# A 128x128 clear with its own wait after each of 142 indirect DMAs that GpSimd issues

## The chip, the cores and the metric

The kernel runs on one core of a Trainium2 chip. The metric is the device time of one execution in microseconds (us); lower is better.

## What is computed

The input x is 4096 tokens (16 sequences of 256) of 128 features. Two blocks with residuals follow each other:

```
x = x + attn_stack(layernorm(x))      # 8 layers: linear attention with 16 heads,
                                      # layernorm, 128 -> 512 -> 128 feed-forward, layernorm; a last layernorm
x = x + moe(layernorm(x))
# moe: xn = layernorm(x) * gamma + beta
#      probs = softmax(xn @ router.T / 1.5); w, idx = top_k(probs, 2) of 8 experts
#      y_e = silu(xn @ W1[e]) @ W2[e];  out = sum over the two chosen experts of w * y_e, plus its input x
```

## The kernel before

Each engine has a program of its own, written out by hand, and the engines meet through semaphores. The tokens are eight "halves" u of 512 tokens, each of four tiles t of 128 tokens. The first three quarters of the time are the eight attention layers. The change touches nothing there. It lies in the last stage, the mixture of experts, which works so:

- The halves form four pairs p, two halves each. For a pair, VectorE computes the two chosen experts of each token and the row of an HBM buffer `xs` to which the token goes, once for each of its two choices k; rows of one expert lie together. ScalarE writes the normalised rows to send into `xrow`.
- GpSimd sends them. `scatter(u, k)` (L782) first waits for the slots (`slot_done`, L786) and the rows (`xrow_done`, L787), then issues four indirect DMAs `xs<-xrow` (L790), one for each tile of 128 rows of 520 bytes. There are 16 calls, so 64 such DMAs.
- The rows of `xs` are taken in 78 blocks b of 128 rows that belong to one expert. Pair 0 gives blocks 0 to 8, pair 1 blocks 9 to 38, pair 2 blocks 39 to 47, pair 3 blocks 48 to 77. Before the first block of each pair SyncE waits in `load_block` until every scatter of that pair has landed (`sent`). It loads a block (`xblk<-xs`) and its expert's first weights, up to eight blocks ahead.
- TensorE flips a block (L1815), multiplies it up (L1825) and down (L1842). ScalarE makes the features (L1025) and the silu (L1019). VectorE's `block_result(b)` (L1480, L1481) copies the row numbers to `y_row` and scales the result into one of YB = 22 result slots.
- GpSimd's `send_block(b)` (L794) waits for the result (`y_done`, L796) and issues one indirect DMA `ys<-...,y_row` (L797) from that slot to the HBM buffer `ys`: 78 such DMAs. It has a bound on its row numbers, unlike the scatters. VectorE waits for the landing of block b-22 before it writes block b's result.
- GpSimd also works out small reciprocal roots: `stack_inv(u)` (L704, L705), `sum_inv(p)` (L711 to L714), `keep_inv(p)` (L777 to L780), `inv_std2` (L602 to L607). A helper `link(ins)` lets an instruction raise GpSimd's own semaphore `p_step` and makes GpSimd wait for that count before it goes on.
- When all results of blocks up to 77 have landed (`y_sent`), SyncE loads the last four halves from `ys` (L469), VectorE adds them (L1488, L1489), and SyncE stores the output (L476). The first four halves are loaded earlier, behind the loads of blocks 72 to 75.

GpSimd's program of this stage is one fixed order (a star is both k, 8 DMAs): `scatter(0,*)`, `sum_inv(1)`, `scatter(1,*)`, `scatter(2,*)`, `stack_inv(4)`, `stack_inv(5)`, `scatter(3,*)`, `inv_std2`, `sum_inv(2)`, `inv_std2`, and then the loop over the 78 blocks, which has the other scatters and roots ahead of some sends:

```
            for b in range(N_BLOCKS):
                if b == 8:
                    for u in (4, 5): scatter(u, 0); scatter(u, 1)      # shortened
                elif b == 14: stack_inv(6); stack_inv(7)
                elif b == 22: sum_inv(3)
                elif b == 33:
                    for u in (6, 7): scatter(u, 0); scatter(u, 1)
                elif b in (50, 53, 56, 59): keep_inv((b - 50) // 3)
                send_block(b)
```

On VectorE the order is fixed too: at block 10 it works out the slots of pair 2 (`weights(2)`, to L1434), at block 22 it waits for `stack_inv(6)`'s result (L1254), at block 34 it works out the slots of pair 3. `scaled_qkv`, a 128x384 buffer, was last used in the layers.

Of the kernel before, what the change touches and what calls it, by code (L numbers as in the profile page):

```python
# [27 lines left out]
P = 128  # L28
# [78 lines left out]
def build(nc, x, rows, cols, wqkv, wo, w1, w2, router, out):  # L107
    ctx = ExitStack()
    with ctx:
        def sb(name, shape, dt=F32):  # L110
            return ctx.enter_context(nc.sbuf_tensor(name, shape, dt))
# [31 lines left out]
        scaled_qkv = sb("scaled_qkv", [P, QKV])  # L143
# [94 lines left out]
        start_of = [sb(f"start_of{p}", [1, STAGE[p]], I32) for p in range(PAIRS)]  # L238
        token_row = sb("token_row", [P, 2, HALVES * T], I32)
        pad = sb("pad", [P, 1, XW])  # L240
        xblk = [sb(f"xblk{k}", [P, XW]) for k in range(RING)]
        y_row = sb("y_row", [P, YB], I32)

# [13 lines left out]
        def y_slot(k):  # L257

            if k < 2 * T:
                return kt[k // T][:, k % T, :]  # L260
            if k < 4 * T:
                return hid[(k // T) % 2][:, 1, (k % T) * P:(k % T + 1) * P]
            return res_f[(k // T) % 2][:, k % T, :]
# [75 lines left out]
        def _(sp):  # L339
# [77 lines left out]
            def load_entries(b):  # L417

                p = STAGE_OF[b]
                at = b - FIRST[p]  # L420
                n = min(ENTRIES, STAGE[p] - at)
                if at == 0:
                    sp.wait_ge(table_done, p + 1)
                for table_of, values, most_of in ((expert_of, experts, EXPERTS - 1), (start_of, starts, XROWS - P)):
                    _, got = nc.values_load_multi_w_load_instructions(
                        table_of[p][0:1, at:at + n], [mybir.EngineType.SP], min_val=0, max_val=most_of)
                    values.update(zip(range(b, b + n), got))
# [64 lines left out]
        def _(pool):  # L492
            g = nc.gpsimd
# [115 lines left out]
            def inv_std1(l, s, h):  # L609
                inv_std(h, mv1_done, var1_done, pow1_done, rstd1_done, upto(l, s, h), x1_done, upto(l, s - 1, h))  # L610
# [83 lines left out]
            def link(ins):  # L694

                steps[0] += 1
                ins.then_inc(p_step, 1)
                pool.wait_ge(p_step, steps[0])
# [76 lines left out]
            def keep_inv(p):  # L775
# [3 lines left out]
                g.tensor_tensor(g_shift[p][:, :], g_std[p][:, :], g_neg[p][:, :], ALU.mult)  # L779
                g.tensor_scalar(g_one[p][:, :], g_std[p][:, :], 1.0, 1.0, ALU.mult, ALU.add).then_inc(fin_ready, 1)  # L780

            def scatter(u, k):  # L782

                if u == 0 and k == 0:
                    pool.wait_ge(filled, 16 * FILLS)
                pool.wait_ge(slot_done, u // 2 + 1)  # L786
                pool.wait_ge(xrow_done, u + 1)  # L787
                for t in range(T):
                    at = (u % 2) * T + t
                    g.indirect_dma_start(  # L790
                        out=xs, out_offset=bass.IndirectOffsetOnAxis(ap=slot_i[u // 2][:, k, at:at + 1], axis=0),
                        in_=xrow[u % XROW][:, k, t, :], in_offset=None).then_inc(sent[u % XROW], 16)

            def send_block(b):  # L794

                pool.wait_ge(y_done, b + 1)  # L796
                g.indirect_dma_start(  # L797
                    out=ys, out_offset=bass.IndirectOffsetOnAxis(ap=y_row[:, b % YB:b % YB + 1], axis=0),
                    in_=y_slot(b % YB), in_offset=None,
                    bounds_check=2 * TOKENS - 1, oob_is_err=False).then_inc(y_sent[b % YB], 16)  # L800

            inv_std1(LAST, 3, 0)
            inv_std1(LAST, 3, 1)
# [4 lines left out]
            inv_std2(LAST, 2, 0)  # L808
            inv_std2(LAST, 2, 1)
            scatter(0, 0)  # L810
            scatter(0, 1)
            sum_inv(1)
            scatter(1, 0)
            scatter(1, 1)
            scatter(2, 0)
# [8 lines left out]
            for b in range(N_BLOCKS):  # L824
                if b == 8:
                    for u in (4, 5):
                        scatter(u, 0)
                        scatter(u, 1)
                elif b == 14:
                    stack_inv(6)  # L830
                    stack_inv(7)
                elif b == 22:
                    sum_inv(3)
                elif b == 33:
                    for u in (6, 7):
                        scatter(u, 0)
                        scatter(u, 1)
                elif b in (50, 53, 56, 59):
                    keep_inv((b - 50) // 3)
                send_block(b)  # L840
# [1076 lines left out]
```

## Time and profile before

| | us |
|---|---|
| median of 3 runs | 1147.17 |
| lowest, highest | 1145.62, 1148.52 |
| the profiled execution's own time | 1146.27 |
| its span in the trace | 1144.5 |
| TensorE busy | 1023.7 (89%) |
| VectorE busy | 796.7 (70%) |
| ScalarE busy | 841.6 (74%) |
| GpSimd busy | 798.1 (70%) |

The profile is one execution. Its rows give busy time by engine and by source line, what ended an engine's idle time, and the chain of work that ended last. POOL is GpSimd, DVE VectorE, ACT ScalarE, PE TensorE, SP SyncE; a "q" behind a name is that engine's sequencer, which fetches, waits and issues. "issue" as a releaser means that the engine waited for nothing that the profile shows. A DMA that GpSimd issues is shown as an instruction of GpSimd (DMA_INDIRECT): the time in which GpSimd prepares the transfer, not that of the transfer.

### The profile page before, as it was taken

The page shows a single profiled execution, that of the slowest core. Times are in us where ns is not written, and L with a number is a line of the kernel's source. Part 1 is how long each engine was busy: PE and PEld are TensorE (multiplying, and loading weights), DVE is VectorE, ACT ScalarE, POOL GpSimd, SP SyncE. Part 2 cuts the span into 40 slices and gives each one's busy share as a digit, 9 for nine tenths or more (in the row PEclk, how much of TensorE's full clock was granted, in tenths as well). Part 3 has the DMA queues.
Part 4 walks back from the last instruction along what each step waited for, and adds up shares of the span by engine and source line. Part 5 has one row for each costly group of instructions (what it writes and reads, how often), then busy time and mean ns, then how long its engine had stood idle before and what let it go on. Part 6 is the DMA issues. An engine that isn't in the chain of part 4 may idle for free.

```text
span 1144.5 us, 26779 instructions
## 1 busy us (share of the span) xinstructions
PE 1023.7 (89%) x7766; PEld 959.2 (84%) x7766; DVE 796.7 (70%) x2770; ACT 841.6 (74%) x1621; POOL 798.1 (70%) x1207
## 2 busy tenths in 40 slices
PE   5899999999999999999799999999998838988992
PEld 4798898999888989989798989899998738987992
DVE  6867777787767878877577777777789965453124
ACT  6777787788867888888688887878886736654572
POOL 5958777667665767676567666766767777776772
PEclk9999999999999999999999999999999859989997
DMA  4100100070024002500520052006000345754684
GB/s 130 47 1 15 38 28 2 15 161 10 2 67 111 11 1 67 111 9 15 102 63 10 15 103 69 2 15 132 24 2 1 89 136 175 196 152 141 209 248 155
DMA packets 85180, 82.50 MB, mean 72 GB/s; under 512 B 6779, under 2 KB 65791, under 8 KB 85024
## 3 DMA queue, kind: packets, MB, share of 16 engines
q1 hardware_dynamic: 80480, 72.18, 24.3%
q0 software_dynamic: 4544, 8.47, 2.1%
q8 instruction: 70, 1.15, 0.4%
q14 instruction: 86, 0.70, 0.2%
HBM read 45.15 MB, written 29.44 MB: 65 GB/s over the span
## 4 chain that ended last, share of the span: by engine, by line
PE 40%; DVE 25%; issue 14%; POOL 9%; ACT 6%; DMA 3%; SPq 3%; DVEq 0%; POOLq 0%; ACTq 0%
PE ps L1676 10%; PE ps L1610 6%; DVE stat L1082 5%; PE ps L1616 4%; PE ps L1642 4%; PE ps L1842 3%; PE ps L1825 3%; ACT s L899 3%; DVE kt L1115 3%; PE ps L1566 2%; PE ps L1565 2%; PE ps L1564 2%; DVE kv L1126 2%; DVE x_lo L1163 2%; DVE mv L1086 2%
## 5 line engine op out<-in xcount | busy, mean ns | idle before, releaser
L899 ACT ACTIVATE s<-s,shift,rstd 128x128 f32<-128x128 f32 x512 | 210.3, 482 | 62.7 <-POOL shift L607 62.4
L1676 PE MATMUL ps<-this_w,hid 128*128 128x128 f32 x2048 | 247.1, 277 | 2.0 <-issue 1.9
L1676 PEld LDWEIGHTS ps<-this_w,hid 128*128 128x128 f32 x2048 | 238.7, 193 | 2.7 <-issue 2.6
L882 ACT ACTIVATE hid<-ps,col 128x512 f32<-128x512 f32 x256 | 157.0, 685 | 9.5 <-PE ps L1566 9.2
L605 POOL TENSOR_TENSOR rstd<-var,neg_half 128x4 f32<-128x4 f32 x136 | 144.1, 1060 | 20.9 <-POOL var L603 17.6
L644 POOL TENSOR_TENSOR res_a<-s,row 128x512 f32<-128x512 f32 x60 | 76.9, 1282 | 78.4 <-ACT s L899 78.4
L1564 PE MATMUL ps<-x_hi,this_w 128*128 128x512 f32 x256 | 110.4, 431 | 3.0 <-DVE x_lo L1163 3.0
L1082 DVE BATCH_NORM_STATS2 stat<-s 128x6 f32<-128x128 f32 x512 | 110.2, 276 | 0.3 <-issue 0.3
L602 POOL TENSOR_SCALAR shift<-mv 128x4 f32<-128x4 f32 x136 | 29.0, 214 | 116.2 <-DVE mv L1086 115.2
L1566 PE MATMUL ps<-x_hi,this_w 128*128 128x512 f32 x256 | 102.2, 399 | 0.0
L1565 PE MATMUL ps<-x_lo,this_w 128*128 128x512 f32 x256 | 102.0, 398 | 0.0
L632 POOL TENSOR_TENSOR res_f<-res_f,row 128x512 f32<-128x512 f32 x64 | 92.6, 1447 | 10.7 <-POOL res_f L630 9.4
L1842 PE MATMUL ps<-heads,hid 128*128 x624 | 87.2, 284 | 8.7 <-DVE kt L1481 4.9
L1616 PE MATMUL ps<-ident,s 128*128 128x128 f32 x480 | 75.0, 280 | 20.0 <-ACT s L899 20.0
L1610 PE MATMUL ps<-kv,heads 128*128 128x144 f32 x512 | 73.0, 297 | 17.8 <-DVE x_lo L1163 15.4
L1842 PEld LDWEIGHTS ps<-heads,hid 128*128 128x128 f32 x624 | 78.9, 198 | 10.8 <-issue 10.3
L1480 DVE COPY y_row<-xblk 128x1 int32<-128x1 int32 x78 | 12.0, 153 | 108.5 <-PE ps L1842 104.5
L1610 PEld LDWEIGHTS ps<-kv,heads 128*128 128x128 f32 x512 | 66.7, 195 | 22.9 <-issue 20.5
L630 POOL TENSOR_TENSOR res_f<-s,row 128x512 f32<-128x512 f32 x64 | 82.3, 1286 | 4.0 <-DVE s L1175 1.7
L1175 DVE TENSOR_TENSOR s<-ps,res_f 128x512 f32<-128x512 f32 x64 | 43.8, 686 | 57.3 <-PE ps L1676 57.2
L790 POOL DMA_INDIRECT xs<-xrow,slot_i x64 | 63.1, 987 | 25.6 <-issue 18.2
L1025 ACT ACTIVATE eq<-ps,col 128x128 f32<-128x128 f32 x78 | 35.6, 456 | 60.2 <-PE ps L1815 60.1
(217 smaller groups left out, 2790.0 us busy)
## 6 DMA issues: line engine op xcount, KB each, us to landing
xs<-pad SPq DMA_DIRECT2D x6, 2925.0 KB, 16.9
res_a<-w SPq DMA_DIRECT2D x39, 256.0 KB
xblk<-xs SPq DMA_DIRECT2D x78, 65.0 KB
raw_w<-w SPq DMA_DIRECT2D x18, 256.0 KB, 7.0
row<-rows SPq DMA_DIRECT2D x9, 512.0 KB, 4.9
this_w<-next_w SPq DMA_DIRECT2D x8, 512.0 KB, 3.5
this_qkv<-next_qkv SPq DMA_DIRECT2D x7, 384.0 KB, 2.6
scaled_w<-w SPq DMA_DIRECT2D x10, 256.0 KB
```

Source lines behind the costliest of these rows:

```text
L605: g.tensor_tensor(rstd[i][:, :], var[i][:, :], neg_half[:, :], ALU.pow).then_inc(pow_sem, 1)
L632: g.tensor_tensor(res_f[h][:, :, :], res_f[h][:, :, :], rows_of(R_B1, lw), ALU.add).then_inc(resf_done, 1)
L882: a.activation(hid[h][:, c, :], ps(3 + h + c), ACT.Gelu, bias=col[:, bass.ds(lw * FF + (C_C1 + c), 1)]).then_inc(hid_done, 1)
L899: ins = a.activation(dst[:, t, :], src[:, t, :], ACT.Identity, bias=shift[i][:, t:t + 1], scale=rstd[i][:, t:t + 1])
L1082: ins = d.bn_stats(stat[i][:, t, :], src[:, t, :])
L1564: t_.matmul(out_, a_hi, b_hi, start=True, stop=False)
L1565: t_.matmul(out_, a_hi, b_lo, start=False, stop=False)
L1566: return t_.matmul(out_, a_lo, b_hi, start=False, stop=True)
L1610: ins = t_.matmul(bank[h][:, t // 2, (t % 2) * KVW:(t % 2 + 1) * KVW], qt[h][:, t * P:(t + 1) * P], kv[h][:, t // 2, :], start=True, stop= ...
L1616: ins = t_.transpose(ps(b)[:, t * P:(t + 1) * P], src[:, t, :], ident[:, :])
L1676: ins = t_.matmul(ps(3 if h == 0 else 6)[:, t * P:(t + 1) * P], hid[h][:, c, t * P:(t + 1) * P], this_w2[:, c, :], start=c == 0, stop=c == ...
L1842: ins = t_.matmul(ps(6 + b % 2)[:, 0:P], hid[b % 2][:, 0, c * P:(c + 1) * P], w2_all[:, bass.ds(expert, 1), c, :], start=c == 0, stop=c == ...
```

## The change

After each indirect DMA in `scatter` and in `send_block` GpSimd clears the first 128 columns of `scaled_qkv`, and through `link` waits for that clear to end before it goes on.

```
+            def pause():
+
+                link(g.memset(scaled_qkv[:, 0:P], 0.0))
+
             def scatter(u, k):
...
                         in_=xrow[u % XROW][:, k, t, :], in_offset=None).then_inc(sent[u % XROW], 16)
+                    pause()
...
             def send_block(b):
...
                     bounds_check=2 * TOKENS - 1, oob_is_err=False).then_inc(y_sent[b % YB], 16)
+                pause()
```

`link` stands above both and is unchanged:

```
            def link(ins):
                steps[0] += 1
                ins.then_inc(p_step, 1)
                pool.wait_ge(p_step, steps[0])
```

## Rows read from the trace of the kernel before

**Rows 1.** Groups of GpSimd, 906 to 1129 us: count, busy us, mean ns, idle before, releasers.
```profile
L790 POOL DMA_INDIRECT xs<-xrow,slot_i x64 | 63.1, 987 | 25.6 <-issue 18.2 <-DVE xrow L1434 5.9 <-DVE res_f L1481 1.2
L797 POOL DMA_INDIRECT ys<-kt,y_row x32 | 31.6, 987 | 11.6 <-issue 8.2 <-DVE kt L1481 2.8 <-ACT xrow L1000 0.3
L797 POOL DMA_INDIRECT ys<-hid,y_row x28 | 29.0, 1037 | 11.5 <-issue 8.0 <-DVE hid L1481 3.2 <-DVE res_f L1481 0.3
L797 POOL DMA_INDIRECT ys<-res_f,y_row x18 | 17.7, 982 | 5.5 <-issue 5.2 <-DVE kt L1481 0.3
```

**Rows 2.** Chain that ended last, 984 to 1004 us: start, us, what.
```profile
985.27 0.30 issue
985.57 0.96 POOL xs L790
...
999.63 0.98 POOL ys L797
1000.61 0.07 issue
...
1000.96 1.05 POOL f_std L705
...
1002.04 1.15 DVE res_a L1254 x4
```

**Rows 3.** Timeline of GpSimd: start, us, instruction, idle before it and its releaser.
```profile
906.70 1.22 POOL L790 DMA_INDIRECT xs<-xrow,slot_i  x1 [1.03 <-issue]
...
972.77 0.96 POOL L790 DMA_INDIRECT xs<-xrow,slot_i  x1 [2.08 <-DVE xrow L1434]
...
1034.63 0.96 POOL L790 DMA_INDIRECT xs<-xrow,slot_i  x1 [3.83 <-DVE xrow L1434]
...
1118.16 0.97 POOL L797 DMA_INDIRECT ys<-kt,y_row  x1 [1.64 <-DVE kt L1481]
1121.46 0.97 POOL L797 DMA_INDIRECT ys<-hid,y_row  x1 [2.33 <-DVE hid L1481]
1123.36 1.40 POOL L797 DMA_INDIRECT ys<-hid,y_row  x1 [0.92 <-DVE hid L1481]
1125.37 1.40 POOL L797 DMA_INDIRECT ys<-hid,y_row  x1 [0.62 <-issue]
1127.08 1.34 POOL L797 DMA_INDIRECT ys<-hid,y_row  x1 [0.30 <-issue]
```

**Rows 4.** The one clear of 128x128: duration ns min/median/max, start, shape.
```profile
L495 POOL MEMSET ident<- x1: 205/205/205, 0.8 to 0.8; 128x128 f32 x1
```

**Rows 5.** The timeline of GpSimd around a long root and send 14.
```profile
1002.52 1.01 POOL L705 TENSOR_TENSOR f_std<-f_var,neg_half 128x4 f32<-128x4 f32 x1
1003.71 1.07 POOL L797 DMA_INDIRECT ys<-hid,y_row  x1 [0.18 <-issue]
```

**Rows 6.** The same timeline around `sum_inv(3)` and send 22.
```profile
1014.47 1.67 POOL L713 TENSOR_TENSOR n_std<-n_var,half 128x8 f32<-128x8 f32 x1
1016.21 0.20 POOL L714 TENSOR_TENSOR n_shift<-n_std,g_neg 128x8 f32<-128x8 f32 x1
1016.93 1.09 POOL L797 DMA_INDIRECT ys<-kt,y_row  x1 [0.51 <-issue]
```

**Rows 7.** L797's sequencer instructions, 1117 to 1118.5: count, ns, first and last start.
```profile
L797 POOLq MOVE  x1: 29/29/29, 1117.4 to 1117.4; - x1
```

**Rows 8.** The same, 959.5 to 965.4 us.
```profile
L797 POOLq MOVE  x8: 29/29/41, 959.8 to 963.6; - x8
```

**Rows 9.** L787's sequencer instructions, 972 to 973 us, in the same columns.
```profile
L787 POOLq EVENT_SEMAPHORE  x1: 17/17/17, 972.5 to 972.5; - x1
```

**Rows 10.** Timeline of VectorE: what released the DMAs at 972.77 and 1118.16.
```profile
972.34 0.16 DVE L1434 TENSOR_TENSOR xrow<-ex,total 128x4 f32<-128x4 f32 x1
...
1117.05 0.34 DVE L1481 TENSOR_SCALAR kt<-ps,xblk 128x128 f32<-128x128 f32 x1
```

**Rows 11.** Chain that ended last: TensorE's first block of pair 3.
```profile
1064.08 0.90 PE ps L1825 x8
```

More of the change, by code:

```diff
@@ L780, in keep_inv, with pause @@
                 g.tensor_scalar(g_one[p][:, :], g_std[p][:, :], 1.0, 1.0, ALU.mult, ALU.add).then_inc(fin_ready, 1)
+            def pause():
+                link(g.memset(scaled_qkv[:, 0:P], 0.0))
             def scatter(u, k):
@@ L792, in scatter @@
                         in_=xrow[u % XROW][:, k, t, :], in_offset=None).then_inc(sent[u % XROW], 16)
+                    pause()
             def send_block(b):
@@ L800, in send_block @@
                     bounds_check=2 * TOKENS - 1, oob_is_err=False).then_inc(y_sent[b % YB], 16)
+                pause()
             inv_std1(LAST, 3, 0)
```

## Prediction

> **What bounds the kernel now.** I read the page's busy times first (the table above): TensorE has 89%, GpSimd 70%. That average is over two different stages, and the change lies only in the second. So I went on to GpSimd's groups between its first scatter (906.7 us) and its last send (1128.4 us) [rows 1, 3]. The 142 indirect DMAs take 63.1+31.6+29.0+17.7 = 141.4 us there, and the idle time just before them is 25.6+11.6+11.5+5.5 = 54.2 us. The reader is to see what that idle time is made of: 18.2+8.2+8.0+5.2 = 39.6 us has the releaser "issue", a fixed 0.30 us between two DMAs and nothing that another engine could shorten. Less than 15 us is a wait for VectorE. With the small roots between them, GpSimd is taken for nearly all of the 221.7 us. In steady state a DMA costs 0.96+0.30 = 1.26 us (scatter) or 0.98+0.30 = 1.28 us (send) [rows 2].
>
> The chain of waits says whether that matters. From 984.3 to 1002.0 us it runs through GpSimd alone: scatters, sends, then the root L705, which VectorE needs at block 22 (L1254) [rows 2]. At the start it runs through the first 16 scatters, and it ends through the last send at 1127.08 [rows 3]. Between 1004 and 1034 us, and from 1064.08 us on for most of pair 3, the chain is TensorE's blocks [rows 11], but GpSimd is only just behind: it waits for VectorE 2.08 us before the scatters of pair 2, 3.83 us before those of pair 3, and in total some 5 us at the last sends [rows 3]. These three places are all the slack that GpSimd has. What it gets beyond them lengthens the kernel.
>
> **The change.** It adds 142 clears, each with a wait that holds GpSimd's whole queue: what stands behind each is the next scatter or send, and behind those the roots for VectorE and ScalarE. Nothing is removed. No other engine gets work. I count by what comes after a pause in GpSimd's order: 61 times a scatter DMA, 71 times a send, 9 times a small root (after scatters of u=0, 2, 3, and sends 13, 21, 49, 52, 55, 58), and once nothing. 61+71+9+1 = 142.
>
> The clear itself: the trace has one of the same shape, 0.205 us [rows 4]. A compute instruction starts 0.07 us after a DMA's end ("issue" at 1000.61) [rows 2]; between nothing and that I take 0.05 us. A DMA right behind a compute instruction also takes longer, 1.07 and 1.09 us instead of 0.96 to 0.98 [rows 5, 6]; I take 1.09.
>
> What is left is the time from the clear's end to the next DMA, and it decides the case. No row shows a DMA behind a wait for a clear, so it is bounded by near rows:
> - Lower, 0.18 us: send 14 starts 0.18 us after a long root that it needn't wait for [rows 5].
> - Scatter released late: the sequencer's wait of L787 ends at 972.5, the DMA starts at 972.77 [rows 3, 9]; VectorE's L1434 ended at 972.34+0.16 = 972.50 [rows 10]. That is 0.27 us. The DMA had been made ready behind the wait.
> - Send released late: the sequencer's MOVE of L797 (it stands between the wait for `y_done` and the DMA and carries the bound) is at 1117.4, the DMA at 1118.16 [rows 3, 7]. VectorE had ended at 1117.05+0.34 = 1117.39 [rows 10], so 0.77 us. And for GpSimd's own wait: L713 ends at 1014.47+1.67 = 1016.14, which frees L714 and the MOVE behind it; send 22 starts at 1016.93, 0.79 us after [rows 6].
> - Upper, 1.03 us: the very first scatter after what released it [rows 3]. Several waits stand ahead of it, so I keep it as the end of what can be and not as a usual case.
>
> In the kernel before this is hidden. The 8 MOVEs between 959.8 and 963.6 us are 0.54 us apart while DMAs in a row are 1.28 us apart [rows 2, 8]: the sequencer runs ahead. The pause takes that lead away, because the MOVE may not pass the wait for the clear. I therefore take 0.27 us for a scatter (no MOVE, its wait can sit in front of a finished DMA) and 0.79 us for a send.
>
> - Scatter behind a pause: 0.05+0.205+0.27+1.09 = 1.61 us, against 1.265: +0.35. Times 61: +21.
> - Send behind a pause: 0.05+0.205+0.79+1.09 = 2.13 us, against 1.28: +0.85. Times 71: +60.5.
> - Root behind a pause: +0.25. Times 9: +2.3.
> - Sum: +83.8 us of GpSimd's time.
>
> From this goes the slack. Before the scatters of pair 2, 2.08-0.30 = 1.8; before pair 3's, 3.83-0.30 = 3.5; before the last sends (1.64+2.33+0.92+0.62) - 4x0.30 = 4.3 [rows 3]. Each is used up if what GpSimd waited for moves less than GpSimd. Pair 2's slots come after block 10, which hangs on the landing of the 32nd scatter; from there GpSimd has 8 sends, about +6 us, more than 1.8. Pair 3's slots hang on L705's end at 1003.5 [rows 5] (the scatter at 1034.63 is 31 us later); GpSimd has 19 sends in between, +16 us, more than 3.5. At the end TensorE's 30 blocks of pair 3 take about 2.1 us each, some 62 us from 1064.08 to just before the last send [rows 3, 11], while 45 sends of 2.13 us and four `keep_inv` (each some 2.5 us, by L713 and L714 of like work) take 106 us from the last scatter on [rows 6]: GpSimd ends last by far, and the 22 result slots only make TensorE wait. The last three DMAs took 1.40, 1.40 and 1.34 instead of 1.09 beside VectorE's adds; these adds are over by then, -0.9. What follows the last send (1127.08 to 1144.5) stays.
>
> 83.8-1.8-3.5-4.3-0.9 = +73.3 us. Profiled execution: 1146.27+73.3 = 1219.6. The median of the runs is 0.9 above that execution, inside its spread of 2.9, so I forecast 1220.
>
> One rule of the Trainium skill speaks against the high price of the sends. "Perfetto Trace Analysis", section on the SWDGE DMA instruction, has the sequencer push an instruction into a hardware wait queue and go on to fetch and decode the next, while the semaphore wait is done in the queue. By that every DMA would be ready behind its wait, sends too; the scatter's 0.27 us agrees [rows 3, 9], the send's 0.77 us does not [rows 7]. The sum by it is the first rival.
>
> **The rivals.**
> 1. *Sends resume like scatters* (the sequencer makes them ready behind the wait). Then 132x0.35+2.3 = +48.5, less the same 10.5 of slack: +38, 1184. For it: MOVE and DMA run ahead when nothing waits [rows 8]. Against: the late send at 0.77 us [rows 7]. This is the case that the Trainium skill's page would give.
> 2. *Scatters resume like sends*: a DMA behind its own wait isn't prepared, and the 972.77 row is short only because a separate sequencer wait stood ahead of it. Then 132x0.85+2.3-10.5 = +104, 1250. For it: `p_step` would be waited for by the DMA itself, which that row doesn't show; the first scatter took 1.03 us to start [rows 3].
> 3. *The clear fits in the 0.30 us gap*, with no lead lost: 0.05+0.205+0.18-0.30 = +0.14 each, times 132, +2.3, -10.5: +10, 1157. Against: `link` waits.
> 4. *Not slower at all.* The 1.26 us of a DMA could be back-pressure: GpSimd fills a queue that drains at that rate, and a pause is then taken out of the next DMA's time. This decides if the DMAs after an idle time are much shorter than those in a row, by the 0.5 us or more that a pause costs. Then the time is 1146, or a little less if transfers then land sooner. Against: after 2.08 and 3.83 us of idle a DMA still took 0.96 us [rows 3].
> 5. *The clears aren't there or are no cost because GpSimd has room* (70% busy on the page): 1147. The rows of the tail exclude it but for the 10 us above.
>
> **How the numbers follow.** Forecast 1220: 0.50. Rival 1: 0.20. Rival 2: 0.20. Rival 3: 0.05. Rivals 4 and 5 together: 0.04. The last 0.01 is the upper bound for all DMAs (1.03 us: some +135). The range takes in rivals 1 and 2 with a few us for a clear of 0.17 to 0.25 us (142 of them: 5 us): 1179 to 1256. A measurement of this kernel can tell about 0.3% (3.4 us) from no change. Slower by over 0.3%: 0.96; within: 0.03; faster: 0.01.
>
> **What would show it.** In the changed kernel's trace: 142 clears of about 0.2 us on GpSimd. A scatter every 1.6 us and a send every 2.1 us; the MOVE of a send after the clear's end and the DMA 0.74 us behind it. The waits of L790 for L1434 gone. The chain in the last 240 us is GpSimd's; TensorE's busy time unchanged but thinner. The time before 906 us unchanged. The prediction is wrong if the send starts within 0.3 us of the clear's end, if the scatter needs 0.8 us, or if a DMA behind a clear takes back 0.96 us (132x0.12 = 16 us less).

## The result and the profile after

The changed kernel takes 1202.88 us (median of 8 runs, 1200.32 to 1203.70) against 1146.75 us (8 runs): ratio 1.0487, 95% interval 1.0476 to 1.0499, 56 us slower. The forecast was 1220 us with a range of 1179 to 1256. The direction and the mechanism came out; the size was 17 us too large, and one term of the sum, the length of a transfer behind a clear, was 16 us too large. The time by itself would not have decided the case: the first rival (1184 us) is 19 us off, the forecast 17. What decides is the trace.

The profiled execution has a span of 1200.4 us, 55.9 us over that of before. First, where in time the 55.9 us lie. The windows cut each kernel at its first scatter and its last send; the columns are window, length, busy time (and instructions) of PE, PEld, DVE, ACT, POOL, granted TensorE clock, DMA share and rate. The kernel before:

```profile
0.00:906.00 906.00, 843.25 (x6183) 783.98 (x6184) 691.86 (x2290) 718.31 (x1370) 632.59 (x1021) 0.98 0.19 46
906.00:1127.00 221.00, 180.46 (x1586) 175.23 (x1584) 97.44 (x472) 123.30 (x252) 164.16 (x185) 0.92 0.56 167
1127.00:1144.50 17.50, 0.00 (x0) 0.00 (x0) 7.40 (x11) 0.00 (x0) 1.34 (x1) 0.57 0.68 221
```

The changed kernel:

```profile
0.00:907.00 907.00, 842.78 (x6184) 782.96 (x6185) 691.69 (x2290) 717.95 (x1370) 632.50 (x1021) 0.99 0.19 46
907.00:1184.00 277.00, 179.49 (x1585) 174.58 (x1583) 99.40 (x473) 123.75 (x252) 195.35 (x327) 0.84 0.45 134
1184.00:1200.40 16.40, 0.00 (x0) 0.00 (x0) 5.54 (x8) 0.00 (x0) 0.77 (x2) 0.50 0.72 224
```

All of it lies between the first scatter and the last send: 221 us became 277. TensorE's busy time there is the same, 180.46 and 179.49 us, so the lower granted clock (0.84 against 0.92, a mean over a stretch in which TensorE is idle for longer) isn't the cause. GpSimd's grew by 31 us only. The other 25 us must be time in which GpSimd is not shown as busy, and that is the part of a pause that the clear's own duration doesn't tell.

GpSimd's groups in that stretch, to be held against [rows 1]:

```profile
L795 POOL DMA_INDIRECT xs<-xrow,slot_i x64 | 64.0, 1000 | 18.7 <-POOL scaled_qkv L785 16.9 <-issue 1.7
L785 POOL MEMSET scaled_qkv<- 128x128 f32 x142 | 31.6, 223 | 0.1
L803 POOL DMA_INDIRECT ys<-kt,y_row x32 | 31.6, 988 | 26.1 <-POOL scaled_qkv L785 19.4 <-issue 5.6 <-DVE hid L1488 1.1
L803 POOL DMA_INDIRECT ys<-hid,y_row x28 | 27.7, 991 | 20.2 <-POOL scaled_qkv L785 17.9 <-issue 2.3
L803 POOL DMA_INDIRECT ys<-res_f,y_row x18 | 17.7, 982 | 13.9 <-POOL scaled_qkv L785 9.3 <-DVE kt L1488 4.6
```

Two things are to be seen. The transfers themselves got no longer (141.0 us for all 142, 141.4 before). The idle time before scatters fell, from 25.6 to 18.7 us, since the waits for VectorE's L1434 (5.9 us in [rows 1]) are gone, while that before sends rose from 28.6 to 60.2 us.

The two rhythms stand in the timeline of GpSimd: scatters at the start, sends near the end (start, us, instruction, idle before and its releaser).

```profile
909.33 0.96 POOL L795 DMA_INDIRECT xs<-xrow,slot_i  x1 [0.28 <-POOL scaled_qkv L785]
910.30 0.22 POOL L785 MEMSET scaled_qkv<- 128x128 f32 x1
910.79 0.96 POOL L795 DMA_INDIRECT xs<-xrow,slot_i  x1 [0.28 <-POOL scaled_qkv L785]
...
1161.67 0.97 POOL L803 DMA_INDIRECT ys<-kt,y_row  x1 [0.77 <-POOL scaled_qkv L785]
1162.63 0.23 POOL L785 MEMSET scaled_qkv<- 128x128 f32 x1
1163.63 0.97 POOL L803 DMA_INDIRECT ys<-kt,y_row  x1 [0.77 <-POOL scaled_qkv L785]
```

A scatter comes every 1.46 us (1.26 before), a send every 1.96 to 1.97 us (1.28 before). The clear takes 0.22 to 0.23 us in both; the next scatter starts 0.28 us after it, the next send 0.77 us after it. The send's MOVE, which before ran several sends ahead [rows 8], now stands between the clear and its own send (line L803's instructions, 1161 to 1164.7 us):

```profile
L803 POOL DMA_INDIRECT ys<-kt,y_row x2: 972/972/972, 1161.7 to 1163.6; - x2
L803 POOLq MOVE  x1: 29/29/29, 1162.9 to 1162.9; - x1
```

The clear ended at 1162.86, the MOVE is at 1162.9, the transfer at 1163.63.

VectorE pays for it where it needs a root of GpSimd. One of its waits from 906 us on (what waited, for what, us in total, times, longest): before, then after.

```profile
DVE res_a L1254 <- POOL f_std L705: 6.4, 1, 6.4
```

```profile
DVE res_a L1261 <- POOL f_std L706: 19.7, 1, 19.7
```

### The profile page after: what moved, and what is told of

Its sections match the earlier page's. It is cut to its first block, busy times and chain, and to the rows that moved or that the text cites. A ratio compares the mean times of both kernels' runs of the same rounds, so it can differ in the third digit from the quotient of the medians.

```text
span 1200.4 us, 26997 instructions
## 1 busy us (share of the span) xinstructions
PE 1022.3 (85%) x7766; PEld 957.5 (80%) x7766; DVE 796.6 (66%) x2770; ACT 841.7 (70%) x1621; POOL 828.6 (69%) x1349
## 4 chain that ended last, share of the span: by engine, by line
PE 33%; DVE 22%; POOL 21%; issue 17%; ACT 5%; DMA 1%; POOLq 1%; SPq 0%; DVEq 0%; ACTq 0%
PE ps L1683 10%; POOL ys L803 6%; POOL xs L795 5%; PE ps L1617 5%; DVE stat L1089 5%; PE ps L1623 3%; PE ps L1649 3%; PE ps L1571 3%; PE ps L1573 3%; PE ps L1572 3%; POOL scaled_qkv L785 3%; ACT s L906 3%; DVE kt L1122 3%; DVE x_lo L1170 2%; DVE kv L1133 2%
## 5 line engine op out<-in xcount | busy, mean ns | idle before, releaser
L606 POOL TENSOR_TENSOR rstd<-var,neg_half 128x4 f32<-128x4 f32 x136 | 144.1, 1060 | 20.9 <-POOL var L604 17.6
L1617 PE MATMUL ps<-kv,heads 128*128 128x144 f32 x512 | 71.8, 293 | 18.7 <-DVE x_lo L1170 15.5
L1623 PEld LDWEIGHTS ps<-ident,s 128*128 128x128 f32 x480 | 56.2, 142 | 29.7 <-ACT s L906 24.6
```

Of the source, the lines that this page charges most:

```text
L606: g.tensor_tensor(rstd[i][:, :], var[i][:, :], neg_half[:, :], ALU.pow).then_inc(pow_sem, 1)
L1617: ins = t_.matmul(bank[h][:, t // 2, (t % 2) * KVW:(t % 2 + 1) * KVW], qt[h][:, t * P:(t + 1) * P], kv[h][:, t // 2, :], start=True, stop= ...
L1623: ins = t_.transpose(ps(b)[:, t * P:(t + 1) * P], src[:, t, :], ident[:, :])
```

## The experiments

All gains and losses below are against the kernel before in the same call: (ratio - 1) x 1146.75 us. The change itself is +55.8 by that measure. The theory ("lost lead"): GpSimd bounds the last stage, and a pause costs its clear plus the time in which the next transfer is made ready, which the sequencer's lead had hidden; that time is short for a scatter and long for a send, on account of the send's MOVE. The rivals: the clear itself is the price; every pause costs the same; or sends are slow for another reason (VectorE's results, their target).

### One half of the change each

```
 # scatter_only: no pause() in send_block
 # send_only: no pause() in scatter
```

> The pause stands after the 64 scatter transfers alone. Theory of the lost lead (a pause costs the clear plus the time in which the sequencer makes the next transfer ready, and that is short for a scatter, long for a send): a scatter every 1.46 us as in the changed kernel, +0.20 each on 61 of them, +0.3 on three roots, 13 us; 1.8 us of slack before pair 2's scatters goes off: +11, 1158 us. Rival (every pause has the same price, whatever follows it): 64/142 of the change's 56 us, +25, 1172 us.

Measured: 1160.55 us, ratio 1.0081 (1.0055 to 1.0108), +9.3 us.

> The pause stands after the 78 sends alone. Lost lead: a send every 1.97 us, +0.69 on those 71 that a send or a scatter follows behind a pause, some 50 us, less all of the slack of 10: +41, 1188 us. Rival (same price for every pause): 78/142 of 56, +31, 1178 us.

Measured: 1190.63 us, ratio 1.0342 (1.0325 to 1.0359), +39.2 us.

64 pauses cost 9 us and 78 pauses cost 39. The same price for every pause (25 and 31 us) is out by both. The two sum to 48.5, not to 55.8. In send_only the slack is used up. In scatter_only nearly all of it is still there, as GpSimd's waits show (line, what it waited for, us in total, times, longest):

```profile
POOL xs L795 <- POOL scaled_qkv L785: 16.4, 59, 0.3
POOL xs L795 <- DVE xrow L1440: 6.7, 2, 4.1
```

6.7 us of waiting for VectorE's slots (5.9 before): pauses on the scatters alone delay VectorE's blocks as much as they delay GpSimd at those places. From the first scatter's start to the last send's, the profiled executions take 220.4 us (before), 232.7 (scatter_only), 261.3 (send_only) and 276.0 (changed): +12.3 and +40.9 make 53.2 of the 55.6 us, and 0.7 us of slack that both halves use up is part of the rest. The larger part of the shortfall in the medians is scatter_only's own spread: its six runs lie between 1154.73 and 1164.36 us, the profiled one at 1163.15. Why they spread so wide is open.

### The clears without the wait, and the wait without the clears

```
 # lagged: three parts of the buffer in turn, each clear waits for the third before it
-                link(g.memset(scaled_qkv[:, 0:P], 0.0))
+                n = clears[0]
+                if n >= 3:
+                    pool.wait_ge(p_step, counts[n - 3])
+                g.memset(scaled_qkv[:, n % 3 * P:n % 3 * P + P], 0.0).then_inc(p_step, 1)
+                steps[0] += 1
...                                                          (clears and counts are kept up)
 # wait_only: GpSimd's own end of each indirect transfer raises p_step
+                    steps[0] += 1
...                                                          (in scatter and in send_block)
-                        in_=xrow[u % XROW][:, k, t, :], in_offset=None).then_inc(sent[u % XROW], 16)
-                    pause()
+                        in_=xrow[u % XROW][:, k, t, :], in_offset=None,
+                        engine_sem=p_step).then_inc(sent[u % XROW], 16)
+                    pool.wait_ge(p_step, steps[0])
```

> All 142 clears stay, but go in turn to three parts of the retired buffer, and each waits only for the clear three before it, so that the sequencer keeps a lead. Lost lead: a transfer every 1.37 us (0.97, the clear 0.22, 0.18 to the next), for sends and scatters alike, +0.1 each, 15 us less part of the slack: 1153 to 1158 us. Rival (the clears themselves cost, by their time on GpSimd or by the port that it shares with VectorE): as the changed kernel, 1203 us.

Measured: 1154.52 us, ratio 1.0035 (1.0019 to 1.0050), +4.0 us. In its timeline:

```profile
1014.63 0.97 POOL L811 DMA_INDIRECT ys<-res_f,y_row  x1 [0.16 <-issue]
1015.60 0.23 POOL L790 MEMSET scaled_qkv<- 128x128 f32 x1
1015.99 0.97 POOL L811 DMA_INDIRECT ys<-res_f,y_row  x1 [0.17 <-issue]
```

A send every 1.36 us with its clear in between: 142 clears of 0.23 us are 32 us of GpSimd's busy time, and most of it fell into the gap between two transfers (0.17 us are left of 0.30, some 18 us in all) and into the slack. So a clear that isn't waited for at once is nearly free, and the clears don't cost by holding up VectorE either.

> No clears; GpSimd waits after each indirect transfer until it has itself finished that instruction. Lost lead: a scatter about as before (0.97 and 0.28), a send every 1.74 us (0.97 and 0.77), +0.46 on 71 sends, 33 us less 10 of slack: +23, 1170 us. Rival (the clear is the price): no change, 1147 us.

Measured: 1174.35 us, ratio 1.0210 (1.0192 to 1.0227), +24.1 us. In its timeline:

```profile
1131.43 0.97 POOL L806 DMA_INDIRECT ys<-res_f,y_row  x1 [0.77 <-DMA ys<-res_f,y_row]
1133.17 0.98 POOL L806 DMA_INDIRECT ys<-res_f,y_row  x1 [0.77 <-DMA ys<-res_f,y_row]
```

No work was added, and 24 of the 56 us are there: a send every 1.74 us. The median gap ahead of a scatter in this kernel is 0.305 us, just as before. The other 31.7 us of the change are the 142 clears at 0.22 us each, 31.6 us: the clear is part of the price after all, but only behind a wait, which keeps it out of the gap.

### More and less clear

```
 # twice: the link(...) line stands twice
 # tiny:  link(g.memset(scaled_qkv[:, 0:1], 0.0))
```

> Two clears with a wait each after every indirect transfer. GpSimd as the bound of the whole last stage: the second clear adds 0.22 us and the 0.08 us between linked instructions, 142 times 0.30, +42 us over the changed kernel, 1245 us. Rival (the preparation of a send overlaps the pause, or TensorE bounds part of the stage by now): clearly less than 42 us on top.

Measured: 1241.14 us, ratio 1.0821 (1.0804 to 1.0838), +94.1 us, 38.3 over the change. The second clear costs 0.26 us, not 0.30, in GpSimd's timeline:

```profile
1202.13 0.97 POOL L804 DMA_INDIRECT ys<-kt,y_row  x1 [0.77 <-POOL scaled_qkv L786]
1203.09 0.23 POOL L785 MEMSET scaled_qkv<- 128x128 f32 x1
1203.38 0.20 POOL L786 MEMSET scaled_qkv<- 128x128 f32 x1
1204.35 0.97 POOL L804 DMA_INDIRECT ys<-kt,y_row  x1 [0.78 <-POOL scaled_qkv L786]
```

A send every 2.22 us against 1.96, times 142 is 37 us. All that is added on GpSimd reaches the end, so no slack is left.

> The clear is of one column instead of 128. By the small clears of the constants at the start (0.10 us against 0.20) a pause gets 0.11 us shorter, 142 times, 16 us less than the changed kernel: 1187 us. Rival (the wait alone is the price): 1203 us, no change.

Measured: 1186.42 us, ratio 1.0337 (1.0322 to 1.0353), +38.6 us, 17 less than the change. The clear of one column takes 0.12 us instead of 0.22 (14 us for all), and the rest of the pause is unchanged:

```profile
1150.65 0.12 POOL L785 MEMSET scaled_qkv<- 128x1 f32 x1
1151.55 0.97 POOL L803 DMA_INDIRECT ys<-kt,y_row  x1 [0.78 <-POOL scaled_qkv L785]
```

### Is it the MOVE?

```
 # scatter_bound: on the changed kernel; bound_no_pause: on the kernel before
-                        in_=xrow[u % XROW][:, k, t, :], in_offset=None)
+                        in_=xrow[u % XROW][:, k, t, :], in_offset=None,
+                        bounds_check=XROWS - 1, oob_is_err=False)
```

> The changed kernel, with a bound on the scatters' row numbers like that of the sends (none is ever over it), so that a scatter too has the MOVE ahead of it. Lost lead by the MOVE: the scatter behind a pause starts 0.77 us after the clear instead of 0.28, a scatter every 1.96 us, 61 times 0.5: +30, 1233 us. Rival (sends are slow for their wait on VectorE's result or their target, not for the MOVE): 1203 us.

Measured: 1232.32 us, ratio 1.0734 (1.0717 to 1.0750), +84.2 us, 28.3 over the change (32.4 us between the spans of the two profiled executions). The scatters now behave like sends:

```profile
913.59 0.97 POOL L795 DMA_INDIRECT xs<-xrow,slot_i  x1 [0.80 <-POOL scaled_qkv L785]
914.55 0.23 POOL L785 MEMSET scaled_qkv<- 128x128 f32 x1
915.58 0.97 POOL L795 DMA_INDIRECT xs<-xrow,slot_i  x1 [0.80 <-POOL scaled_qkv L785]
```

0.80 us instead of 0.28 ahead of 61 scatters is 32 us, for a bound that no row ever reaches.

> The kernel before, with the bound on the scatters and no pause. Lost lead: the MOVE is made ahead of time where nothing waits for GpSimd itself, so a scatter still comes every 1.26 to 1.28 us: 1147 us, at most +1. Rival (the bound makes a scatter longer by itself, which would explain the 30 us with the pause): about +30, 1177 us.

Measured: 1150.78 us, ratio 1.0007 (0.9997 to 1.0017), +0.8 us (-0.3 to 1.9). The bound alone costs nothing that these runs can tell; its timeline:

```profile
914.22 0.97 POOL L790 DMA_INDIRECT xs<-xrow,slot_i  x1 [0.30 <-issue]
915.50 0.97 POOL L790 DMA_INDIRECT xs<-xrow,slot_i  x1 [0.30 <-issue]
```

Bound and pause together cost what neither costs alone. The bound brings the MOVE: L795 has none in the changed kernel and one ahead of each scatter in scatter_bound, and behind a clear it stands 0.03 us after the clear's end. That the MOVE is what puts the making ready of the transfer behind the wait is read from this order; bound and MOVE can't be had apart here. Sends are not slow for VectorE's results or for their target in HBM.

### The term that was mis-sized

```
-                link(g.memset(scaled_qkv[:, 0:P], 0.0))
+                link(g.tensor_scalar(scaled_qkv[:, 0:4], scaled_qkv[:, 4:8], 1.0, 0.0, ALU.mult, ALU.add))
```

> The changed kernel, with the clear replaced by a 128x4 tensor_scalar that reads and writes the retired buffer (0.20 us, about as long as the clear's 0.22). It asks for the step of the prediction that was mis-sized: a transfer behind a root took 1.09 us, behind a clear 0.97. If it is the kind of instruction ahead of it (a clear reads nothing), a transfer takes 1.09 us here: 132 times 0.12, +16 us over the changed kernel, less 3 for the shorter instruction: 1216 us. If it is the place in the stream (first transfer of a run), it takes 0.97 us here too: 1200 us.

Measured: 1216.71 us, ratio 1.0578 (1.0559 to 1.0596), +66.3 us, 10.4 over the change (this call's kernel before was at 1149.55 us, so the ratio counts and not the time). Its groups:

```profile
L795 POOL DMA_INDIRECT xs<-xrow,slot_i x64 | 66.8, 1044 | 18.7 <-POOL scaled_qkv L785 16.9 <-issue 1.7
L785 POOL TENSOR_SCALAR scaled_qkv<-scaled_qkv 128x4 f32<-128x4 f32 x142 | 31.4, 221 | 5.1
```

Behind this instruction a transfer takes 1.014 us in the median, behind a clear 0.967 to 0.972, and the instruction itself starts 0.036 us after the transfer ahead of it (5.1 us for 142), the clear at once (0.1 us). With the sends' part the transfers are 5.9 us longer in total, and 5.9+5.0 = 10.9 us is about the 10.4 measured. So the kind of the instruction ahead matters, but this is only part of the 0.12 us that I had added: neither of the two outcomes written down held as it stood. Why a transfer behind the roots takes 1.09 us and not 1.01 is open. It isn't the kind of the last instruction alone: L781, the last of `keep_inv`, is a tensor_scalar too (128x8, 0.20 us), and the four sends behind it take 1.09 us in this kernel as in the changed one. Longer chains of different instructions stand there, and that wasn't tried.

### A version that beats both

```
                 if b == 8:
...
                         scatter(u, 1)
-                elif b == 14:
                     stack_inv(6)
                     stack_inv(7)
```

> The kernel before with one move and no pause: the two roots that VectorE waits for at block 22 (6.4 us) go from ahead of send 14 to right behind the scatters of pair 2, six sends earlier. GpSimd as the bound: VectorE's wait goes, and pair 3's slots come up to 6 us earlier, of which GpSimd can use its 3.5 us of idle time there: 1143 to 1144 us. Rival (TensorE's blocks bound that part as well): 1147 us, no change.

Measured: 1142.01 us, ratio 0.9953 (0.9939 to 0.9966), 5.4 us faster than the kernel before. VectorE's wait for L705 is gone. GpSimd's wait ahead of the scatters (5.9 us for L1434 in [rows 1]) is down to 2.4:

```profile
L790 POOL DMA_INDIRECT xs<-xrow,slot_i x64 | 62.8, 981 | 22.1 <-issue 18.5 <-DVE xrow L1433 2.4 <-DVE res_f L1480 0.9
```

That is the 3.5 us forecast. The other 1.9 us of the ratio is little more than the interval's half width (1.5 us). In the profiled execution the idle time ahead of the last sends is also 0.8 us shorter than in the kernel before; whether that comes of the move wasn't tried.

## Why the prediction was right, and where it was off

- *What bounds the stage.* Right. The reading that GpSimd has about 10 us of slack and no more in the last stage [rows 1, 3] carried the sign. The second clear of twice reached the end in full, and GpSimd's waits for L1434 vanished in the changed kernel. Of the chain that ended last, from 907 to 1184 us, TensorE's two costliest lines hold 1.9% and 1.3% there; in the kernel before they hold 24.4% and 20.9% from 1004 to 1128 us, where GpSimd was only just behind.
- *Send behind a pause.* 0.79 us taken from [rows 3, 6, 7, 10]; the median of 71 is 0.774. Right, and with its reason as far as it can be shown: scatter_bound and bound_no_pause show that it is the bound, which brings the MOVE, together with the wait. The rule of "Perfetto Trace Analysis" (Trainium skill, section on the SWDGE DMA instruction), by which a waiting instruction leaves the sequencer free to decode the next, agrees with the scatters (0.28 us) and not with the sends (0.77 us), where the MOVE stands between the wait and the transfer. The first rival falls.
- *Scatter behind a pause.* 0.27 us taken from [rows 3, 9, 10]; the median of 61 is 0.278. Right. The second rival (0.8 us for scatters too, 1250 us) falls; the 1.03 us of the first scatter was what I had taken it for, that one start (1.03 again after).
- *A transfer behind a clear takes 1.09 us.* This is the term that was mis-sized. The value came from [rows 6] and holds behind roots, in the changed kernel too; behind a clear the median is 0.967 (scatter) and 0.972 (send). 132 x 0.12 = 16 us too much: all 142 transfers take 141.0 us, 141.4 before. The prediction named this as a way to be wrong, with this amount; the nearest row was of another kind of instruction, and its value should have been the upper end rather than the value taken.
- *The gap ahead of the clear.* 0.05 us taken, none measured: 7 us too much. The clear: 0.205 taken, 0.223 on average: 2.6 us too little. That the errors in the sum lie on both sides, 23 us too much and 5 too little, is luck.
- *Slack.* 9.6 us taken off, and at the three places nothing of it is left: the scatters of pairs 2 and 3 start 0.28 us after the clear, and waits for VectorE's results show only where a send would start 0.77 us after the clear anyway (one of 1.1 us apart).
- *Not in the sum.* In the changed kernel one send starts 2.0 us after the clear (below), and four start 1.1 us after it; 2.6 us together. 73.3-16-7+2.6+2.6 = 55.5, against 55.9 in the span.
- *The third rival* (the clear fits in the gap, +10 us) was wrong for the change but is near what lagged shows: +4.0 us. What I had counted against it, the wait in `link`, is the difference.
- *Not slower.* Out: transfers were no shorter after a pause (0.97 us), so their 0.96 us isn't back-pressure.

## What to carry to other kernels

An engine that is busy 70% of the whole may have no room at all in one stage: count its fixed gaps ("issue") as taken before pricing an added instruction. A wait for an engine's own last instruction can cost more than that instruction, because it takes away the sequencer's lead. What the lead was worth depends on what comes next: here nothing ahead of a scatter (a gap of 0.305 us in wait_only, as before) and about half a microsecond ahead of a send. The wait also keeps the added instruction out of gaps that it would else have filled. If an ordering is needed, wait for something several steps back, as lagged does at a fourteenth of the price. In these kernels a bound on an indirect transfer cost nothing that could be told as long as the sequencer ran ahead, and half a microsecond each where it couldn't.

## What the runs showed of the hardware that was not expected

- A bound on an indirect transfer puts a MOVE on GpSimd's sequencer, and the transfer starts 0.74 us after it at the earliest; with a wait just ahead, the bound moves a transfer from 0.28 to 0.80 us behind the wait.
- A transfer takes 0.97 us behind a clear, 1.01 behind a 128x4 tensor_scalar, 1.07 to 1.09 behind the roots (medians).
- The 114th indirect transfer (send 49) starts late in each of the seven kernels whose sends stand behind a wait: the changed one, wait_only, tiny, twice, scatter_bound, copy_pause and send_only. It starts 1.97 to 1.98 us after its MOVE instead of 0.74. In the changed kernel its MOVE is at 1117.3, the transfer at 1119.3:

```profile
L803 POOL DMA_INDIRECT ys<-kt,y_row x2: 967/972/976, 1116.1 to 1119.3; - x2
L803 POOLq MOVE  x1: 29/29/29, 1117.3 to 1117.3; - x1
```

It isn't the place in the instruction stream that counts: twice has 113 more clears ahead of this transfer than the changed kernel, send_only has 64 fewer and wait_only none, and it is the 114th in all of them. It goes with the count of indirect transfers, or with something about this send; which, and why, wasn't tried. The smaller delays (1.1 us instead of 0.77) do move: transfers 37, 74, 113 and 142 in the changed kernel, 61 in twice, 97 and 126 in scatter_bound. In the kernel before the MOVE of the 114th stands 7.0 us ahead of its transfer, which starts after the usual 0.30 us, so a delay of 2.0 us can't be seen there.
